# Masked ranks in two parts, spread by two single-pass products in the fourth step

## The diff under test

The masked ranks um are split in a high part (ScalarE, `um_high`) and a low part (VectorE, `um_low`), both float32r, in step 1. The spread becomes two products, one for each part, and all four selector matrices are now float32r. TensorE issues the spread in step 3 instead of step 2, behind the first seven down products of that step, and `w_high` and `w_low`, which read its result, move from step 2 to step 3. `x_high` moves from step 3 to step 1, and in the steps with extra work ScalarE's `split_high` now comes ahead of it. The warm-up operand lies in the last part of the x ring, which gives room for the new tiles. The first group's order on ScalarE and VectorE is changed in the same way. GpSimd's program is untouched.

```diff
-        ks = sb("sums", [P, 2 * P], F32)
-        kr = sb("selectors", [P, 2 * P], F32R)
+        kr = sb("selectors", [P, 4 * P], F32R)
+
+        def selector(n):
+            return kr[:, n * P:(n + 1) * P]
...
+        um_hi, um_lo = sb("um_hi", [P, GT], F32R), sb("um_lo", [P, GT], F32R)
...
-        warm = sb("warm", [P, CW], BF16)
+        warm = xr[:, X_RING * XW - CW // 2:].bitcast(BF16)
...
+            def um_high(g):
+                act.wait_ge(um_ready, g + 1)
+                reached(act, w_ready, g - 1)
+                copy(um_hi[:, :], um[:, :]).then_inc(um_hi_ready, 1)
...
             for g in range(1, NG):
...
                     take_gate(g, c)
...
-                    if c == 2 and g + 1 < NG:
+                    if c == 3 and g + 1 < NG:
                         w_high(g + 1)
-                    if c == 3 and g + 2 < NG:
+                    split_high(g, c)
+                    if c == 1 and g + 1 < NG:
+                        um_high(g + 1)
+                    if c == 1 and g + 2 < NG:
                         x_high(g + 2)
-                    split_high(g, c)
...
                 dve.wait_ge(u_ready, g + 1)
+                reached(dve, um_hi_ready, g - 1)
+                nc.vector.tensor_tensor(by_batch(um[:, :]), by_batch(u_ps), mask, ALU.mult).then_inc(um_ready, 1)
+
+            def um_low(g):
+                dve.wait_ge(um_hi_ready, g)
                 reached(dve, w_ready, g - 1)
-                nc.vector.tensor_tensor(by_batch(um[:, :]), by_batch(u_ps), mask, ALU.mult).then_inc(um_ready, 1)
+                nc.vector.tensor_tensor(um_lo[:, :], um[:, :], um_hi[:, :], ALU.subtract).then_inc(um_split, 1)
...
                     split_low(g, c)
-                    if c == 2 and g + 1 < NG:
+                    if c == 1 and g + 1 < NG:
+                        um_low(g + 1)
+                    if c == 3 and g + 1 < NG:
                         w_low(g + 1)
...
             def spread_u(g, route):
-                pe.wait_ge(um_ready, g + 1)
+                pe.wait_ge(um_split, g)
...
                 with pe.If(route[1] == 0):
-                    nc.tensor.matmul(w_ps, ks[0:UW, 0:P], um[0:UW, :], start=True, stop=True).then_inc(w_ready, 1)
+                    nc.tensor.matmul(w_ps, selector(SUM_SLOT)[0:UW, :], um_lo[0:UW, :], start=True, stop=False)
+                    nc.tensor.matmul(w_ps, selector(SUM_SLOT)[0:UW, :], um_hi[0:UW, :], start=False, stop=True).then_inc(w_ready, 1)
...
                     if g + 1 < NG:
                         if c == 0:
                             down_ranks(g + 1, route_of(g + 1))
-                        if c == 2:
+                        if c == 3:
                             spread_u(g + 1, route_of(g + 1))
```

More of the change, by code:

```diff
@@ L189, in program @@
         u_ready, um_ready = sem("u_ready"), sem("um_ready")
+        um_hi_ready, um_split = sem("um_hi_ready"), sem("um_split")
         w_ready, w_hi_ready, w_copied = sem("w_ready"), sem("w_hi_ready"), sem("w_copied")
@@ L492, in _ @@
             sel_copy(2)
+            um_high(1)
             split_high(0, 4)
+            take_gate(0, 5)
+            split_high(0, 5)
             w_high(1)
-            take_gate(0, 5)
             sel_copy(3)
-            split_high(0, 5)
             x_high(2)
@@ L530, in _ @@
             nc.vector.memset(ones_row[:, :], 1.0)
-            nc.vector.memset(warm[:, :], 0.0).then_inc(warm_ready, 1)
+            nc.vector.memset(warm, 0.0).then_inc(warm_ready, 1)
             dve.wait_ge(a_hi_ready, 1)
@@ L559, in take_consts @@
                 dve.wait_ge(consts_in, 16)
-                nc.vector.tensor_copy(ks[:, :], kb[:, 0:SELHI * P])
-                nc.vector.tensor_copy(kr[:, :], kb[:, SELHI * P:4 * P]).then_inc(consts_ready, 1)
+                nc.vector.tensor_copy(kr[:, :], kb[:, :]).then_inc(consts_ready, 1)
             def find_routes():
@@ L648, in _ @@
             make_h(0, 4)
+            um_low(1)
             split_low(0, 4)
-            w_low(1)
             make_h(0, 5)
             split_low(0, 5)
+            w_low(1)
             for g in range(1, NG):
@@ L718, in select @@
                 dst = sel_ps[:, 0:w_width(n)]
-                nc.tensor.matmul(dst, kr[:, 0:P], ag_hi[:, ag_columns(n)], start=True, stop=False)
-                nc.tensor.matmul(dst, kr[:, P:2 * P], ag_lo[:, ag_columns(n)], start=False, stop=True).then_inc(sel_ready, 1)
+                nc.tensor.matmul(dst, selector(SELHI), ag_hi[:, ag_columns(n)], start=True, stop=False)
+                nc.tensor.matmul(dst, selector(SELLO), ag_lo[:, ag_columns(n)], start=False, stop=True).then_inc(sel_ready, 1)
             def down_ranks(g, route):
@@ L749, in spread_u @@
                 with pe.If(route[1] == 0):
-                    nc.tensor.matmul(w_ps, ks[0:UW, 0:P], um[0:UW, :], start=True, stop=True).then_inc(w_ready, 1)
+                    nc.tensor.matmul(w_ps, selector(SUM_SLOT)[0:UW, :], um_lo[0:UW, :], start=True, stop=False)
+                    nc.tensor.matmul(w_ps, selector(SUM_SLOT)[0:UW, :], um_hi[0:UW, :], start=False, stop=True).then_inc(w_ready, 1)
                 with pe.Else():
-                    nc.tensor.matmul(w_ps, ks[:, P:2 * P], um[:, :], start=True, stop=True).then_inc(w_ready, 1)
+                    nc.tensor.matmul(w_ps, selector(SUM_ALL), um_lo[:, :], start=True, stop=False)
+                    nc.tensor.matmul(w_ps, selector(SUM_ALL), um_hi[:, :], start=False, stop=True).then_inc(w_ready, 1)
             def gate_up(g, c, route):
@@ L836, in _ @@
             for _ in range(WARMUP):
-                nc.tensor.matmul(bank[6][:, :], warm[:, 0:P], warm[:, :], start=True, stop=True)
+                nc.tensor.matmul(bank[6][:, :], warm[:, 0:P], warm, start=True, stop=True)
             for n in range(2):
```

## What the kernel has to compute

```python
B_sel, A_sel = B[adapter_ids], A[adapter_ids]          # one adapter per batch
Bx = jnp.einsum('bni,bri->bnr', x, B_sel)              # down to 16 ranks
c = jnp.einsum('bnr,bor->bno', Bx, A_sel)              # up to 512 features (scaling is 1)
gate = c @ (gate_w * gate_s).T                         # 512 -> 1376, int weights
up = c @ (up_w * up_s).T
h = jax.nn.silu(gate) * up
out = x + h @ (down_w * down_s).T                      # 1376 -> 512
```

## Where the time went without the edit

| | before |
|---|---|
| time, median of three runs | 304.94 us |
| time of the profiled execution | 306.27 us |
| span of the profile | 304.2 us |
| mean granted TensorE clock | 0.974 |
| TensorE busy (PE) | 281.9 us, 93% |
| TensorE weight loads (PEld) | 265.7 us, 87% |
| VectorE busy (DVE) | 178.6 us, 59% |
| ScalarE busy (ACT) | 139.0 us, 46% |
| GpSimd busy (POOL) | 134.8 us, 44% |
| share of PE in the chain that ended last | 84% |
| GpSimd idle until w was finished (L343 <- L605) | 104.4 us in 14 waits |

### Profiler output for the unedited kernel

How to read it: one execution, slowest core, us unless ns; L and a number is a source line. 1 busy time by engine, 2 the same in 40 slices (tenths; PEclk the granted TensorE clock), 3 DMA queues, 4 the chain that set the end, 5 groups by cost and what they waited for, 6 DMA issues and landing times.

```text
span 304.2 us, 6686 instructions
## 1 busy us (share of the span) xinstructions
PE 281.9 (93%) x2126; PEld 265.7 (87%) x2126; DVE 178.6 (59%) x323; ACT 139.0 (46%) x243; POOL 134.8 (44%) x189
## 2 busy tenths in 40 slices
PE   8729884999999999999999999999999999899993
PEld 2529872999999999999999899999999999799993
DVE  2054444476767566676767765757676768646721
ACT  3312536454636454545455544445464646425500
POOL 6214481846454628191918280908273728030000
PEclk9978999799999999999999999999999999979998
DMA  7999618996565555738374747372938383811122
GB/s 268 352 409 408 141 36 198 219 215 198 153 168 154 147 156 130 209 94 240 93 238 124 231 93 245 82 273 73 247 89 238 103 263 97 246 49 45 30 78 60
DMA packets 43357, 52.43 MB, mean 172 GB/s; under 512 B 7617, under 2 KB 38721, under 8 KB 40866
## 3 DMA queue, kind: packets, MB, share of 16 engines
q0 software_dynamic: 4128, 27.76, 28.7%
q1 hardware_dynamic: 37730, 21.23, 26.6%
q10 hardware_dynamic: 1440, 2.59, 2.4%
HBM read 18.65 MB, written 8.39 MB: 89 GB/s over the span
## 4 chain that ended last, share of the span: by engine, by line
PE 84%; DMA 5%; issue 3%; DVE 3%; ACT 2%; POOL 1%; SPq 1%; POOLq 0%; DVEq 0%; ACTq 0%
PE bank L830 57%; PE bank L763 16%; PE bank L729 6%; DMA sort_consts<-sort_consts_dram 5%; PE bank L750 3%; DVE h L611 1%; PE bank L706 1%; ACT h_split L411 1%; DVE ag L590 1%; ACT silu L454 1%; PE bank L719 0%; ACT ag_all L411 0%; ACT ag_hi L411 0%; ACT xt_hi L411 0%; POOL ag_lo L335 0%
## 5 line engine op out<-in xcount | busy, mean ns | idle before, releaser
L830 PE MATMUL bank<-h_split,down_t 128*128 128x256 f32 (+1 forms) x1408 | 191.7, 286 | 2.5 <-issue 2.4
L830 PEld LDWEIGHTS bank<-h_split,down_t 128*128 128x128 f32 (+1 forms) x1408 | 178.7, 192 | 7.3 <-issue 7.2
L616 DVE TENSOR_TENSOR h_split<-h,h_split 128x512 fp32r<-128x512 f32 x96 | 70.6, 736 | 44.1 <-ACT h_split L411 44.1
L611 DVE TENSOR_TENSOR h<-silu,bank 128x512 f32<-128x512 f32 x96 | 61.6, 641 | 45.4 <-ACT silu L454 44.3
L343 POOL TENSOR_TENSOR w_slot<-w,slot_mask 128x256 fp32r<-128x256 f32 x60 | 39.6, 687 | 104.4 <-DVE w L605 104.4
L411 ACT ACTIVATE h_split<-h 128x512 fp32r<-128x512 f32 (+2 forms) x97 | 58.0, 598 | 56.4 <-DVE h L611 55.2
L454 ACT ACTIVATE silu<-bank 128x512 f32<-128x512 f32 x96 | 53.8, 561 | 54.9 <-PE bank L763 54.9
L330 POOL TENSOR_TENSOR xt_lo<-x_ring,xt_hi 128x256 fp32r<-128x256 f32 x64 | 52.8, 854 | 13.8 <-ACT xt_hi L411 13.8
L624 DVE SCALAR_TENSOR_TENSOR x_ring<-bank,down_scale,x_ring 128x256 f32<-128x256 f32 x64 | 30.6, 477 | 8.4 <-PE bank L830 8.4
L763 PE MATMUL bank<-w,ag_lo 128*128 128x256 f32 (+1 forms) x154 | 25.2, 282 | 0.3 <-issue 0.3
L763 PEld LDWEIGHTS bank<-w,ag_lo 128*128 128x128 f32 (+1 forms) x154 | 21.1, 187 | 0.5 <-issue 0.5
(11 more groups left out here) (85 smaller groups left out, 200.7 us busy)
## 6 DMA issues: line engine op xcount, KB each, us to landing
ag_lo<-ag_all POOLq DMA_DIRECT2D x7, 1376.0 KB, 7.2
ag_hi<-ag_all POOLq DMA_DIRECT2D x6, 1376.0 KB, 7.3
x_ring<-x_in_dram SPq DMA_DIRECT2D x120, 64.0 KB, 2.4
out_dram<-x_ring SPq DMA_DIRECT2D x120, 64.0 KB, 2.3
h_split<-w_gu_dram POOLq DMA_DIRECT2D x3, 1024.0 KB, 12.8
down_t<-w_down_dram POOLq DMA_DIRECT2D x4, 704.0 KB, 23.5
ag_all<-ag_hi SPq DMA_DIRECT2D x6, 344.0 KB, 6.9
ag_all<-ag_lo SPq DMA_DIRECT2D x6, 344.0 KB, 6.4
```

Source lines behind the costliest of these rows:

```text
L611: nc.vector.tensor_tensor(used(h, s % 2, c), used(silu, s % 2, c), used_ps(up_ps[s % 2], c), ALU.mult).then_inc(h_ready, 1)
L616: nc.vector.tensor_tensor(split_part(g, 1, c), used(h, s % 2, c), split_part(g, 0, c), ALU.subtract).then_inc(lo_ready, 1)
L830: last = nc.tensor.matmul(y_ps[q % 2], down_t[0:size, c, n, :], h_split[0:size, g % 2, part, n, :], start=start, stop=stop)
```

## On the chip

Run time went up by 8.1%.

| | before | after |
|---|---|---|
| time, median of four runs each | 304.96 us (302.27 to 306.99) | 328.88 us (326.66 to 330.2) |
| span of the profile | 304.2 us | 327.2 us |
| mean granted TensorE clock | 0.974 | 0.949 |
| TensorE busy | 281.9 us, 93% | 284.6 us, 87% |

The ratio is 1.0809 with a 95% interval of 1.0708 to 1.0909: slower. The predicted time was 328 us.

The account below looks back on a forecast made before the run. TensorE was taken to bound the kernel (93% busy), with GpSimd's loop 0.28 us short of it; a loss of 23.6 us in that loop, less 0.8 us at spreads outside it, gave 328 us, between 318 and 338.

Parts of the forecast that it names:

- The loop with 0.28 us to spare: GpSimd's masks and x split beside TensorE: later w makes TensorE wait 2.3 us each group, period near 16.9 instead of 14.89.
- When w is finished: VectorE in step 3: h_split ends about 224.15, then w at 224.6, where the trace before has 222.39.
- The gain at the spread: TensorE's spread: two single-pass products about 0.25 us against 0.63, saving 0.38 us in 15 groups, 5.7 us at most.
- The added splits and the early x_high: Two splits on ScalarE and VectorE, about 0.4 us each, and x_high moved forward: nothing expected of either.
- The sum: Loss over thirteen x: 11 x 2.0 + 2 x 0.8 = 23.6 us, less 0.8 us at spreads outside the loop.
- The clock: TensorE's pauses may lower its granted clock, 0.97 before, which would add to the time; no size given.

## Afterwards

### Why the prediction was right, and which of its steps were not

**The cause.** The change made the kernel slower, from 304.96 to 328.88 us, because the spread was moved from step 2 to step 3, and with it w, for which GpSimd waits ahead of its two jobs: masking w into four slots and making the low part of a later x. TensorE's rank products of the next group need that x. They waited 19.7 us in the changed kernel and 0.4 us before. What shows it: with GpSimd's two jobs exchanged and nothing else changed, the kernel took 306.15 us. With only the place undone (the spread and the making of w back in step 2), it took 308.58 us. The other way round, the kernel before with the spread and w moved to step 3 and the high part of x to step 1, and still the single fp32 product, took 325.38 us. The Trainium skill, in "TensorE: Matmul & The Clock Gate", Architectural detail, says that GpSimd's queue is strictly first in, first out on each of its Q7 processors. The traces agree: the high part of x lay ready for 7.9 us (237.97 to 245.85) while GpSimd waited for w and masked it.

**The loop with 0.28 us to spare.** The prediction saw that GpSimd ended its two jobs only 0.28 us before the rank products wanted the x, and that a later w turns this into a wait that returns in each group. That was read rightly. It put the wait at 2.3 us and the period of a late group with one slot (all eight batches in one adapter slot) at 16.9 us; the trace has waits of 2.0 us and periods of 16.8 us, where 14.9 was measured before. In the groups with two slots it put the loss at 0.8 us, and they went from 17.0 to 17.8.

**When w is finished.** It was put 10.7 us behind the rank products and came after 10.9, and x_low took 2.97 us instead of the assumed 3.27. Two small errors of opposite sign.

**The gain at the spread.** This step failed in size: 0.38 us for each spread, from an estimate of 0.25 us for the two products. They hold TensorE for 0.42 us, so the gain is 0.21 us, 3.2 us over 15 groups and not 5.7. With GpSimd's jobs exchanged and x no longer awaited, the period was 14.68 us where it had been 14.89: that is the whole of it. In the changed kernel itself TensorE waits in each of those groups, and nothing of the gain is seen.

**The added splits and the early x_high.** Of the two small splits of um and of the copy of x moved to step 1, the prediction expected nothing. This step failed. The 1.04 us copy of x holds up silu of step 2: the products that silu reads had ended at 236.97, and it started at 237.88. Through it h of step 3 comes later, behind which VectorE finishes w. With the copy back in step 3 the period fell from 16.77 to 16.38 us. The kernel took 323.62 us, 5.3 us less, a part of which is the clock below. The splits cost less, and less surely: with um left whole, w came 0.2 us earlier in each group, and with the two products in step 2 the spread stood 0.34 us behind the low part of um.

**The sum.** It gave the loop 23.6 us, at 2.0 us for each of eleven groups and 0.8 us for two. But eight of the twelve measured periods are ordinary one-slot ones. Two more contain the long form of the rank products, 16 wide ones, where TensorE had more work and less to lose (16.5 us became 17.8 in one of them). Without the slow clock the twelve periods lost 18.3 us (22.4 less 4.1). The clock's 4.1 us and a start 2.7 us longer, in which the thirteenth wait lies, less an end 2.1 us shorter, make up the 23.0 us between the spans. The mechanism and the period were foreseen; that the total came within 1 us is in part luck.

**The clock.** The prediction named it as something that could add, and gave it no time. It added 4.1 us in the profiled execution: behind three of the pauses TensorE ran at a granted clock of 0.50. Another execution of the same kernel, at the mean clock of the kernel before (0.974), still took 326.66 us, so the slowdown does not rest on it. With eight products put into each wait no such stretch was left in those groups, and the kernel took 325.91 us. "TensorE: Matmul & The Clock Gate" in the Trainium skill, Part 1, says that the clock falls to half when the engine has been idle and recovers under work. The trace agrees as to the two levels, but only three of twelve pauses of 0.8 to 1.9 us brought it, and why these three is open.

**The start.** With GpSimd's jobs exchanged, where no x is awaited there, the rank products of group 3 still start 2.5 us later than before. In the first groups the spread's result is finished 2.3 us after the spread starts instead of 1.6, behind more work on ScalarE and VectorE. Between 55 and 60 us TensorE's granted clock was 0.50 in that kernel and 0.64 in the changed one, where it had been 0.85. This is read from traces alone; which of the reordered steps does it was not tried.

### What to carry to other kernels

Before moving a step later on a busy engine, follow its result through the idle engines: what waits for it, what stands behind it in their order, and who waits for that. GpSimd was busy for 44% of the span, and yet had 0.28 us of slack per group, because its order put a job that could run early behind one that could not. Moving a result by one step cost 1.9 us in each group with one slot; exchanging the two jobs gave it back, and is the first thing to try where an in-order engine waits long and then ends late. It only undid the loss: the kernel was then as fast as before (306.15 us against 305.36).

### What the runs showed of the hardware

- GpSimd's work stretches with VectorE's. Four masks took 2.34, 2.79 or 3.29 us, the last with two h_split subtractions (both operands in SBUF) beside them, the middle one with one in the groups looked at, the first with only a tail in common. The Trainium skill, "GPSIMD Engine Reference", Key points, says that the two engines share SBUF interfaces and contend when VectorE has two SBUF inputs; the traces agree, with about 0.5 us more for each such subtraction, which itself took 0.69 to 0.98 us. It cost half of the gain of finishing w 1.0 us earlier.
- Two single-pass products in one accumulation hold TensorE for 0.42 us at 64 rows and 256 columns, and the fp32 product that they replace for 0.63 us. That is a ratio of three to two.
- Behind 3 of 12 pauses of 0.8 to 1.9 us TensorE's granted clock was 0.50, for 2.56 us in the one looked at. All three were of 1.83 to 1.87 us, and two other pauses of 1.87 us did not bring it. With the pauses filled down to 0.94 us it was 1.00 throughout the twelve groups.
